# Loading two weight matrices by quarters, and a first normalisation by root and reciprocal

## What was changed

ku and vu are loaded as quarter, quarter, half instead of half, half. The value groups 0 to 3 are made in two parts of 256 columns, the first with the first quarter. The splitting of the left half of vu is divided accordingly: VectorE rounds the first quarter, ScalarE the second. The first normalisation's inverse root goes from GpSimd's power to ScalarE's root with VectorE's reciprocal. ScalarE therefore loads the table of the root first, and that of Tanh between two drains of value groups.

```diff
-            sp.dma_start(pair[:, :, columns(0)], pair_in[:, :, columns(0)]).then_inc(s["w_vu"], 16)
+            for q, landed in enumerate(("w_vu", "w_vu_second")):
+                sp.dma_start(pair[:, :, quarter_columns(q)], pair_in[:, :, quarter_columns(q)]).then_inc(s[landed], 16)
             sp.dma_start(pair[:, :, columns(1)], pair_in[:, :, columns(1)]).then_inc(s["w_vu_right"], 16)
...
-            for lo, hi in HALVES:
-                inverse_root(lo, hi)
...
+            def quarter_high(t, q):
+                c = quarter_columns(q)
+                pe.wait_ge(s["xhi_made"], t // HALF_TILES + 1)
+                pe.wait_ge(s["wu_hi_made"] if q else s["wu_hi_v"], 1)
+                mm(value_bank(t)[:, c], xn_hi[:, tile(t)], wu_hi[:, c], start=True, stop=False)
+            def quarter_tokens_low(t, q):
+                c = quarter_columns(q)
+                pe.wait_ge(s["xlo_made"], t // HALF_TILES + 1)
+                mm(value_bank(t)[:, c], xn_lo[:, tile(t)], wu_hi[:, c], start=False, stop=False)
+            def quarter_weights_low(t, q):
+                c = quarter_columns(q)
+                pe.wait_ge(s["wu_lo_made"], q + 1)
+                last = mm(value_bank(t)[:, c], xn_hi[:, tile(t)], wu_lo[:, c], start=False, stop=True)
+                if q:
+                    last.then_inc(s["val_made"], 1)
...
             warm(KEEP_WARM[2])
+            for t in range(NT):
+                quarter_high(t, 0)
+            for lo, hi in HALVES:
+                for t in range(lo, hi):
+                    quarter_tokens_low(t, 0)
+                for t in range(lo, hi):
+                    quarter_weights_low(t, 0)
             turn_weights(0)
-            for k in range(4):
-                value_high(k)
-            value_rest(0)
-            value_rest(1)
+            for t in range(NT):
+                quarter_high(t, 1)
+            for t in range(HALF_TILES):
+                quarter_tokens_low(t, 1)
+                quarter_weights_low(t, 1)
             turn_weights(1)
-            value_rest(2)
-            value_rest(3)
+            for t in range(HALF_TILES, NT):
+                quarter_tokens_low(t, 1)
+                quarter_weights_low(t, 1)
             for k in range(4, 7):
                 value_group(k)
...
+            def first_root(n):
+                lo, hi = HALVES[n]
+                act.wait_ge(s["mv_made"], n + 1)
+                a(roots[:, lo:hi], mv[:, lo:hi, 1], ACT.Sqrt, bias=eps[:, 0:1]).then_inc(s["first_root"], 1)
+            load_root()
+            first_root(0)
+            first_root(1)
             turned_high(0)
+            turned_high(1)
             value_weights_high(0)
-            turned_high(1)
             turned_whole(0)
             turned_whole(1)
             value_weights_high(1)
             move_weights(0)
-            for k in range(0, 8, 2):
+            for k in range(0, 6, 2):
                 move_values(k)
+            a(root_loaded[:, :], eps[:, :], ACT.Tanh)
+            move_values(6)
...
+            def normalise_x(n):
+                lo, hi = HALVES[n]
+                dve.wait_ge(s["first_root"], n + 1)
+                v.reciprocal(rstd[:, lo:hi], roots[:, lo:hi]).then_inc(s["first_rstd"], 1)
+                dve.wait_ge(s["first_rstd"], n + 1)
+                normalise(xn, x_tile, lo, hi).then_inc(s["xn_ready"], 1)
...
             value_weights_high(0)
             turned_low(0)
-            value_weights_low(0)
+            value_weights_low(quarter_columns(0), "wu_hi_v", 1)
             turned_low(1)
+            value_weights_low(quarter_columns(1), "wu_hi_made", 1)
             value_weights_high(1)
```

More of the change, by code:

```diff
@@ L283, in columns, with quarter_columns @@
             return slice(half * 512, half * 512 + 512)
+        def quarter_columns(q):
+            return slice(q * 256, q * 256 + 256)
         def value_bank(k):
@@ L295, in castle_moe @@
             logits_made logits_shifted gates_exped route_step cw_ready
-            cwt_made cwt_moved bias_made bias_moved hid_made hid_ready ye_made ye_added ye_weighed shared_added shared_joined ffn_normed ffn_centred result_ready tile_ready last_ye last_root last_rstd eps_made""".split()
-        s = {n: ctx.enter_context(nc.semaphore(n)) for n in names + ["w_vu_right"] + ["w_" + n for n in QKVS]}
+            cwt_made cwt_moved bias_made bias_moved hid_made hid_ready ye_made ye_added ye_weighed shared_added shared_joined ffn_normed ffn_centred result_ready tile_ready last_ye last_root last_rstd first_root first_rstd eps_made""".split()
+        s = {n: ctx.enter_context(nc.semaphore(n)) for n in names + ["w_vu_second", "w_vu_right"] + ["w_" + n for n in QKVS]}
         def p_blocks(dst, src, u, slots):
@@ L553, in value_high @@
                 t, half = value_place(k)
+                assert half == 1
                 pe.wait_ge(s["xhi_made"], t // HALF_TILES + 1)
@@ L557, in value_high @@
                     pe.wait_ge(s["xt_moved"], XT_BANK.index(value_bank(k)) + 1)
-                pe.wait_ge(s["wu_hi_made"], half + 1)
-                pe.wait_ge(s["wu_hi_v"], half + 1)
+                pe.wait_ge(s["wu_hi_made"], 2)
+                pe.wait_ge(s["wu_hi_v"], 2)
                 mm(value_bank(k)[:, :], xn_hi[:, tile(t)], wu_hi[:, columns(half)], start=True, stop=False)
+            def quarter_high(t, q):
+                assert value_bank(t) not in XT_BANK
+                c = quarter_columns(q)
[12 more added lines that the diff above has]
+                    last.then_inc(s["val_made"], 1)
             def value_rest(k):
@@ L568, in value_rest @@
                 mm(value_bank(k)[:, :], xn_lo[:, tile(t)], wu_hi[:, c], start=False, stop=False)
-                pe.wait_ge(s["wu_lo_made"], half + 1)
+                pe.wait_ge(s["wu_lo_made"], 3)
                 mm(value_bank(k)[:, :], xn_hi[:, tile(t)], wu_lo[:, c], start=False, stop=True).then_inc(s["val_made"], 1)
@@ L826, in turn_weights @@
                 m, half = k // 2, k % 2
-                pe.wait_ge(s["w_" + order[m] if m else "w_vu_right" if half else "w_vu"], 16)
+                pe.wait_ge(s["w_" + order[m] if m else "w_vu_right" if half else "w_vu_second"], 16)
                 if k >= 4:
@@ L1124, in value_weights_high @@
             def value_weights_high(half):
-                act.wait_ge(s["w_vu_right" if half else "w_vu"], 16)
-                c = slice(half * 512, half * 512 + 256)
+                act.wait_ge(s["w_vu_right" if half else "w_vu_second"], 16)
+                c = quarter_columns(2 if half else 1)
                 a(wu_hi[:, c], w_raw["vu"][:, c], ACT.Copy).then_inc(s["wu_hi_made"], 1)
@@ L1221, in row_stats, with normalise @@
                 row_variances(lo, hi)
-            def normalise(dst, tiles, lo, hi, rooted=None):
-                dve.wait_ge(s["rstd_made"], rooted or norms[0])
+            def normalise(dst, tiles, lo, hi):
+                if norms[0] > len(HALVES):
+                    dve.wait_ge(s["rstd_made"], norms[0] - len(HALVES))
                 for t in range(lo, hi):
@@ L1556, in _ @@
             dve.wait_ge(s["x_loaded"], 16)
[L1557 to L1560, removed]
+            def normalise_x(n):
[4 more added lines that the diff above has]
+                normalise(xn, x_tile, lo, hi).then_inc(s["xn_ready"], 1)
+            row_sums(x_tile, *HALVES[0])
+            row_moments(*HALVES[0])
+            row_sums(x_tile, *HALVES[1])
+            row_moments(*HALVES[1])
+            normalise_x(0)
+            normalise_x(1)
             def turned_low(n):
@@ L1570, in value_weights_high, with value_weights_low @@
                 dve.wait_ge(s["w_vu_right" if half else "w_vu"], 16)
-                c = slice(half * 512 + 256, half * 512 + 512)
+                c = quarter_columns(3 if half else 0)
                 v.tensor_copy(wu_hi[:, c], w_raw["vu"][:, c]).then_inc(s["wu_hi_v"], 1)
[L1574 to L1578, removed]
+            def value_weights_low(c, made, count):
+                dve.wait_ge(s[made], count)
                 low_part(wu_lo[:, c], w_raw["vu"][:, c], wu_hi[:, c]).then_inc(s["wu_lo_made"], 1)
@@ L1582, in _ @@
             turned_low(0)
-            value_weights_low(0)
+            value_weights_low(quarter_columns(0), "wu_hi_v", 1)
             turned_low(1)
+            value_weights_low(quarter_columns(1), "wu_hi_made", 1)
             value_weights_high(1)
-            value_weights_low(1)
+            dve.wait_ge(s["wu_hi_v"], 2)
+            value_weights_low(columns(1), "wu_hi_made", 2)
             move_values(1)
```

## The computation

```python
x = x + layernorm(attention(layernorm(x), w_qkv, w_out))   # x: 512 tokens x 128 on a core
x = x + layernorm(ffn(layernorm(x), ...))
# layernorm(x) = (x - mean) / sqrt(var + 1e-5), over the 128 columns
# attention: qu, ku, vu, q, k, v = split(x @ w_qkv), 8 heads of 128
la     = where(causal, 0, sigmoid(qu @ ku.T * scale))
su     = la (by blocks of 128 tokens) @ vu
scores = where(causal, q @ k.T * scale, -inf) - silu(su)
out    = softmax(scores) @ v, heads joined, @ w_out
# ffn: a shared expert and the top 3 of 15 experts, weighed by a softmax router
```

## Where the time went without the edit

| | before |
|---|---|
| device time, median of 3 | 128.88 us (128.87 to 129.01) |
| the profiled execution: its time, span of the slowest core | 129.27 us, 127.5 us |
| spans of cores 0 to 7 | 126.6, 127.5, 127.0, 126.5, 126.5, 127.1, 126.6, 127.0 us |
| TensorE busy | 120.2 us (94%) |
| VectorE, ScalarE, GpSimd busy | 94.3, 88.6, 49.2 us |
| chain that ended last: TensorE, DMA, VectorE | 81%, 7%, 6% |
| x_in (256 KB), from issue to landing | 3.0 us |

### One profiled run, no edit

One profiled execution on the slowest core, in us unless ns is written; L12 is line 12 of the kernel. 1 busy time (PEld: TensorE's weight loads), 2 busy tenths in 40 slices (PEclk: granted clock), 3 DMA queues, 4 the chain that ended last, 5 costly groups with the idle time before them and its releaser, 6 DMA issues.

```text
span 127.5 us, 2657 instructions; the slowest of 8 cores (126.5 to 127.5 us)
## 1 busy us (share of the span) xinstructions
PE 120.2 (94%) x909; PEld 113.7 (89%) x909; DVE 94.3 (74%) x317; ACT 88.6 (69%) x236; POOL 49.2 (39%) x84
## 2 busy tenths in 40 slices
PE   6898999999999999999999999999999999999950
PEld 6776899988989999999999989999899999999940
DVE  0764767576896989586887799899773687964993
ACT  4046555687689899889895876965957865798510
POOL 6400000070235547384737474526600274248200
PEclk9999999999999999999999999999999999999999
DMA  3899995190000000000000000000000000001001
GB/s 92 207 209 283 308 303 163 34 294 12 3 8 0 0 0 5 0 0 0 0 5 3 0 0 3 0 5 3 0 0 0 5 0 0 0 0 44 5 0 41
DMA packets 7773, 6.49 MB, mean 51 GB/s; under 512 B 560, under 2 KB 6736, under 8 KB 7760
## 3 DMA queue, kind: packets, MB, share of 16 engines
q1 hardware_dynamic: 7616, 6.26, 18.1%
q10 hardware_dynamic: 144, 0.07, 0.2%
HBM read 6.06 MB, written 0.26 MB: 50 GB/s over the span
## 4 chain that ended last, share of the span: by engine, by line
PE 81%; DMA 7%; DVE 6%; ACT 2%; issue 1%; SPq 1%; POOL 1%; DVEq 0%
PE bank L525 14%; PE bank L527 14%; PE bank L526 14%; PE bank L805 10%; DMA work<-in_w_qkv 7%; PE bank L642 6%; PE bank L611 6%; PE bank L854 4%; PE bank L838 3%; PE bank L658 2%; PE bank L599 1%; PE bank L621 1%; DVE work L1299 1%; DVE late L1472 1%; PE bank L571 1%; PE bank L568 1%
## 5 line engine op out<-in xcount | busy, mean ns | idle before, releaser
L986 ACT ACTIVATE work<-work,neg_max 128x512 f32<-128x512 f32 (+3 forms) x32 | 17.7, 555 | 8.3 <-DVE neg_max L1299 8.3
L438 POOL TENSOR_SCALAR work<-work,row_inv 128x512 f32<-128x512 f32 (+3 forms) x32 | 16.9, 533 | 16.8 <-DVE row_inv L1307 16.8
L1060 ACT ACTIVATE vu<-bank,b 128x256 f32<-128x256 f32 x32 | 14.1, 475 | 4.5 <-PE bank L527 4.4
L805 PE MATMUL bank<-w,vu 128*128 128x128 f32 x116 | 16.4, 276 | 0.0
L1299 DVE CUSTOM_DVE_ANT_0 work<-bank,work 128x512 f32<-128x512 f32 (+3 forms) x32 | 14.9, 482 | 1.8 <-POOL work L429 1.5
L805 PEld LDWEIGHTS bank<-w,vu 128*128 128x128 f32 x116 | 14.7, 191 | 0.1
L1472 DVE SCALAR_TENSOR_TENSOR late<-bank,qu_t,late 128x128 f32<-128x128 f32 x40 | 11.6, 345 | 3.2 <-PE bank L805 3.1
L1243 DVE TENSOR_TENSOR p_lo<-bank,p_hi 128x384 fp32r<-128x384 f32 (+2 forms) x26 | 12.2, 492 | 1.1 <-ACT p_hi L998 1.0
L642 PE MATMUL bank<-ident,work 128*128 128x128 f32 x80 | 11.9, 275 | 0.1
L998 ACT ACTIVATE p_hi<-bank 128x384 fp32r<-128x384 f32 (+2 forms) x26 | 10.8, 456 | 0.5 <-PE bank L642 0.3
L423 POOL TENSOR_TENSOR rstd<-var_eps,half_power 128x2 f32<-128x2 f32 x7 | 4.9, 702 | 15.7 <-DVE var_eps L1217 15.5
(11 more groups left out here) (177 smaller groups left out, 372.0 us busy)
## 6 DMA issues: line engine op xcount, KB each, us to landing
work<-in_w_qkv SPq DMA_DIRECT2D x2, 512.0 KB, 7.9
w<-in_w_qkv SPq DMA_DIRECT2D x2, 512.0 KB, 12.8
late<-in_eW SPq DMA_DIRECT2D x1, 960.0 KB
w<-in_eW SPq DMA_DIRECT2D x1, 960.0 KB
vp_mid<-in_w_qkv SPq DMA_DIRECT2D x1, 512.0 KB, 11.6
vp_last<-in_w_qkv SPq DMA_DIRECT2D x1, 512.0 KB, 12.4
late<-in_w_out SPq DMA_DIRECT2D x1, 512.0 KB, 13.0
x_in<-in_x SPq DMA_DIRECT2D x1, 256.0 KB, 3.0
```

Source lines behind the costliest of these rows:

```text
L438: g.tensor_scalar(probs(u, c), probs(u, c), row_inv[:, c:c + 1], 1.0, ALU.mult, ALU.mult).then_inc(s["row_normed"], 1)
L805: last = mm(YE_BANK[k % len(YE_BANK)][:, tile(t)], hidden[:, e, tile(t)], w2[:, e, :], start=True, stop=True)
L986: a(probs(u, c), probs(u, c), ACT.Exp, bias=neg_max[:, c:c + 1], scale=-1.0, accum_out=row_sum[:, c:c + 1]).then_inc(s["row_exped"], 1)
L1060: a(hidden[:, e, 0:w], HID_BANK[k % len(HID_BANK)][:, 0:w], ACT.Relu, bias=b1[:, e:e + 1]).then_inc(s["hid_ready"], 1)
```

## On the chip

Run time stayed within half a per cent, up by 0.43%.

| | before | after |
|---|---|---|
| device time, median of 4 | 128.88 us (128.81 to 129.01) | 129.31 us (129.21 to 129.51) |
| ratio after to before, 95% interval | | 1.0043 (1.0027 to 1.0059) |
| the profiled execution: time, span of its slowest core | 129.27 us, 127.5 us | 129.21 us, 127.4 us |

The kernel became slower by 0.43 us. Medians are of all executions; ratios leave out executions in which one die ran at a lower clock, so the two can differ a little.

The account below looks back on a forecast made before the run. TensorE was taken as the bound nearly throughout, its start hanging on the right halves' load. A gain of 0.44 us, less 0.05 to 0.1, gave 128.88 - 0.36 = 128.5 us, 8 times in 10 between 128.1 and 129.05.

Parts of the forecast that it names:

- Four matmuls of 512 columns behind the right halves' landing become four of 256: On TensorE after 11.09 us, value groups' low products shrink from 0.92 to 0.48 us, a gain of 0.44 us.
- The right halves land when they landed: Load of ku's and vu's right halves on the slowest core: landing taken as staying at 11.05 us.
- the rival case: Third issue and smaller packets land the right halves 0.9 us later, about 129.3 us; slower had chance 0.17.
- TensorE stands still before the right halves come, so work moved ahead of them is free: Slowest core before 11.09 us: TensorE idles about half a microsecond, so only work taken from behind the landing counts.
- The order on TensorE costs nothing: TensorE's first quarter ahead of the right halves: no cost of reordering was entered in the prediction.
- The new normalisation brings the tokens perhaps 0.2 us earlier: First normalisation with ScalarE's root: tokens perhaps 0.2 us earlier, only helping TensorE finish the first quarter in time.
- Qu's load may hold up its transposes, and the table load the drains: Qu's landing near 13.9 us may slip some tenths, drains about half a microsecond; 0.05 to 0.1 us off for both.
- What comes later is a chain of TensorE: After the start, later work is a TensorE chain, so the remaining 0.36 us gain should reach the end.
- The strongest way to a slower time: Right halves land 0.9 us later, TensorE waits, time about 129.3 us; slower had chance 0.17.

## Review

### Why the prediction was wrong

The forecast was 128.5 us, a gain of 0.36; the kernel took 129.31 beside 128.88.

**The main cause of the measured outcome is that the earlier start was bought with two things that cost more than it gave: the split of the load, and the order that it forces on TensorE.** The split made alone, with all else as before, brought 129.81 us beside 128.69, a ratio of 1.008 (1.0059 to 1.0102), as the second part and all loads of weights behind it were complete later. The changed order with the left halves in a single transfer brought 129.07 beside 128.69, 1.0031 (1.0015 to 1.0048), as TensorE stood still until the weight was rounded; with ku's transposes put back into that time the ratio was 0.9983 (0.9959 to 1.0008). Split and order together, with the old normalisation, brought 129.27, 1.0047 (1.0022 to 1.0071), less than the two costs added, since TensorE begins with the first quarter while the second is under way. The new normalisation alone was 128.88 beside 128.69 (1.001, 0.9994 to 1.0025), no difference that can be told. So the split is the larger cost where it is made alone; within the changed kernel its share and that of the order are not told apart, as 1.0031 without it and 1.0047 with it overlap.

Point by point:

- **Four matmuls of 512 columns behind the right halves' landing become four of 256: 0.44 us.** Right in mechanism and nearly in size. From the transposes that wait for the right halves to those of qu it took 3.14 us after and 3.49 before on the slowest cores, 0.35 us less. And 0.12 us for 256 columns held.
- **The right halves land when they landed.** This was the step that failed. The sum took the landing at 11.05 us as fixed, and kept a later one as the rival case. In the mean of the cores the left halves were complete at 8.10 us where they had been at 7.64, the right halves at 10.25 (9.94), and qu at 13.13 (12.54). With the load split and nothing else changed it was the same: the right halves at 10.20 and qu at 13.09, where kernels with one transfer on the same chip had 9.68 to 9.74 and 12.25 to 12.39.
- **TensorE stands still before the right halves come, so work moved ahead of them is free.** This too was a step that failed. It was read from one core of one execution, and that execution took 129.27 us where the median is 128.88. Of its eight cores two waited there, 0.53 and 0.21 us. On core 3 of that same execution of the kernel before, the right halves landed at 9.46 us and TensorE came to them at 10.07, busy all the way from 7.67; there it is TensorE's work from the first weight on that counts, and work moved within it gains nothing.
- **The order on TensorE costs nothing.** It was left out of the sum. With ku's transposes behind the first quarter's matmuls and a single transfer, TensorE waited for VectorE's rounding of the weight until 8.17 us on core 3, where in the kernel before it had begun transposing at 7.67. That is the kernel of 1.0031 above, and the one of 0.9983, measured on another chip, has the transposes in front again. In the changed kernel itself TensorE waits instead for the second half of the rounded tokens: the first quarter's twelve matmuls took 1.74 to 1.79 us for 1.44 us of work. There the transposes cannot stand in front at no cost, since they need the second quarter too; whether those of the first quarter alone could, no run shows.
- **The new normalisation brings the tokens perhaps 0.2 us earlier.** They came about 0.3 us earlier on the slowest cores (VectorE began to normalise at 5.28 us, not 5.57), and it gave nothing that the time shows.
- **Qu's load may hold up its transposes, and the table load the drains: 0.05 to 0.1 us together.** It took the transposes of qu to begin at 14.35 us; 14.34 is the last matmul ahead of them, and they began at 14.58, so there was more room behind the landing near 13.9 than it reckoned with. On the slowest core nothing waited for qu after the change either, but on core 4 the chain goes through qu's load, which landed at 13.63 us, 0.25 us after TensorE had run out of work, while the right halves had landed there at 10.18. The table load took its 1.28 us and put the drain behind it at 15.23 us where it had been at 14.77, about the half microsecond that was reckoned, and TensorE waited for nothing behind it. The load's length fits the Trainium skill, "ScalarE: Activation LUTs", in the section "What ACT_TABLE_LOAD costs", which has about 1283 ns for the load; the further 1.38 us of drain that it adds isn't seen here, as ScalarE's instruction ahead of the load ended at 13.81 us and the next began 1.30 us after the load did (13.82 to 15.12).
- **What comes later is a chain of TensorE, so what is won at the start reaches the end.** Right: from the first projection on it took 105.1 to 105.2 us on every core traced.
- **The strongest way to a slower time**, right halves 0.9 us later and 129.3 us, named the right side, and its time by accident. They landed 0.3 us later in the mean; the rest came from the other loads and from the order.

Why the slowest core matters here: the time is that of the slowest of eight, and the loads' landings vary from core to core and from one execution to the next, by 1.7 us for the right halves in the kernel before (9.35 to 11.05). The split made alone moved the mean core by 0.73 us (126.60 to 127.33) and the slowest by 1.03 (127.04 to 128.07).

### What to carry to other kernels

Splitting the first load to start earlier is paid by everything behind it on the queue, and by the second part itself: price the landing of all later loads, not only the first part's. Before a wait on the slowest core is taken as the bound, look at the other cores and hold the profiled execution's time against the median; a wait that one core of one execution shows isn't what the typical run gains from. And work that needs only raw data, such as the transposes here, is worth keeping in the time in which another engine prepares the rest.

### What the runs showed of the hardware that was not expected

Two transfers of 256 KB in place of one of 512 KB ended later as a pair: at 7.93 us in the mean of the cores when divided by columns, where the one ended at 7.41 and 7.50 on the same chip, and at 8.98 when divided by matrix, where the one ended at 7.88 on the same chip. Why the division by matrix is so much worse is open.

A wait of TensorE for a load can cost more than its own length. With the load divided by matrix, core 3 waited about 2 us for the left halves, and the granted clock fell to half. Windows of that core: stretch in us, length, busy time of TensorE, its weight loads, VectorE, ScalarE and GpSimd (x instructions), granted clock, DMA share, GB/s.

```profile
6.00:8.00 2.00, 1.91 (x13) 1.47 (x12) 1.00 (x4) 0.39 (x1) 0.56 (x1) 1.00 0.93 251
8.00:10.00 2.00, 0.00 (x0) 0.00 (x1) 0.02 (x1) 0.02 (x1) 0.00 (x0) 0.94 1.02 279
10.00:12.00 2.00, 2.00 (x7) 1.81 (x8) 1.74 (x5) 1.42 (x5) 0.00 (x0) 0.50 0.97 283
12.00:14.00 2.00, 2.00 (x8) 1.53 (x8) 0.69 (x1) 1.27 (x4) 0.00 (x0) 0.71 0.88 304
14.00:16.00 2.00, 2.00 (x12) 1.70 (x11) 1.92 (x3) 0.73 (x2) 0.00 (x0) 1.00 1.01 295
```

Its chain shows what that did to the matmuls:

```profile
10.00 1.11 PE bank L839 x4
11.12 1.71 PE bank L561 x4
...
13.96 0.44 PE bank L839 x4
14.40 0.23 PE bank L569
```

The same four transposes took 1.11 us and, later, 0.44, and four matmuls of 512 columns took 1.71 us, 0.43 each instead of 0.23. A granted clock of 0.50 is 1.2 GHz, and 1.00 is 2.4. By the Trainium skill, "TensorE: Matmul & The Clock Gate", in the section "What's actually happening", these are the two levels to be seen, and the clock is set by how busy TensorE has been; core 3 agrees, with nothing run in the 2 us before it fell. The wait alone doesn't decide it: core 1 waited 1.99 us and fell too, while core 6 waited 2.08 and core 0 1.72 and stayed at 1.00. From ku's left transposes to its right ones core 3 took 3.80 us and core 6 2.41, for the same work. It adds to the cost of this split, but not to that of the change: its slowest core had a mean clock of 0.999.
